# A two-layer graph network on one core: TensorE makes the second layer's query products two steps ahead, and the first layer's edge products three

## The chip, the cores and the metric

The kernel runs on one core of a Trainium2 chip. The metric is device time in microseconds (us), from the start to the end of one execution; lower is better. Times of several runs are given as their median. A core has five engines that work through lists of their own and wait for each other with semaphores: TensorE (PE, matrix products), VectorE (DVE), ScalarE (ACT), GpSimd (POOL) and SyncE (SP, which here issues loads and stores).

## The reference

6250 nodes with 256 features, 200000 edges sorted by their destination `dst`. Both layers are attention over the edges into a node. Layer 0 has 4 heads of 32 and adds a product of the edge attributes to keys and values; layer 1 has one head of 256 and adds a scalar edge weight to the score. Residuals and norms stand behind each, and layer 1 has a feed-forward part too.

```python
# layer 0
e = (ee @ We.T).reshape(-1, HEADS, OUTC)
kj = k[src] + e
alpha = jnp.einsum('ehc,ehc->eh', q[dst], kj) * scale
amax = jax.ops.segment_max(alpha, dst, num_segments=n)
expa = jnp.exp(alpha - amax[dst])
asum = jax.ops.segment_sum(expa, dst, num_segments=n)
msg = (v[src] + e) * (expa / (asum[dst] + 1e-16))[..., None]
out = jax.ops.segment_sum(msg, dst, num_segments=n)
...
# layer 1
scores = jnp.sum(q[dst] * k[src], axis=-1) * scale
scores = scores + (edge_weight[:, None] @ we + be)[:, 0]
seg_max = jax.ops.segment_max(scores, dst, num_segments=n)
exp_s = jnp.exp(scores - seg_max[dst])
denom = jax.ops.segment_sum(exp_s, dst, num_segments=n)
attn = exp_s / jnp.maximum(denom[dst], 1e-12)
out = jax.ops.segment_sum(v[src] * attn[:, None], dst, num_segments=n)
```

## The kernel before

**Phases.** A short planning phase, a pass over the nodes that makes layer 0's rows (`n0`), the edge pass of layer 0, a pass over the nodes between the layers (`n1`), the edge pass of layer 1, and a last pass over the nodes (`n2`). The change lies in the two edge passes, which are one function, `edge(L)`, on every engine, called with L0 and L1.

**Steps and chunks.** An edge pass has 440 steps (NPAIR). A step is one pair of a tile of 512 edges (four groups of 128) and a window of 128 destination nodes; a tile that lies over two windows has two steps. Eight steps (CH) make a chunk, and there are 55 chunks. GpSimd gathers the rows of the source nodes by tile, four indirect DMAs each, up to five tiles ahead of the scores (LEAD), into a ring of 16 tiles. SyncE loads a step's destination row (`dst_row`), query rows (`qw`) and, in layer 0, edge attributes (`ea`) two steps ahead into four places.

**A step's work.**
- one-hot of the edges over the window's nodes (`oht`): ScalarE in layer 0, VectorE in layer 1 (`spread_nodes`, L951)
- PE, `queries`: 12 products of `oht` and `qw` give each edge its query, in one of two buffers in PSUM. A step's products wait until the scores of the step two before are done.
- PE, `bias_products` (layer 1): 4 narrow products, 3 columns each, for the part of the score that depends on the node alone
- PE, `edge_keys` (layer 0): 4 products of the edge attributes `ea` and the weights `w_c`, in one of two buffers. VectorE adds them to the gathered rows (`add_edges`, L960). Those of a step wait until VectorE has added those of the step two before (`added`).
- VectorE, scores: `products` and `scores_of` in layer 0, `dots` in layer 1 (L984, 4 for each step). They wait for the semaphore `q`, which `queries` raises in layer 0, and in layer 1 `bias_products`, behind the queries (in step 1 the other way round).

**A chunk's work.** The softmax over the sorted edges of a chunk is made in one piece, after its eight steps: VectorE masks the scores (`mask_scores`), PE turns them (`turn`, L1413 and L1414), ScalarE copies the penalties (`pen_r`, L729), VectorE scans for the running maxima (`scan_tiles`), and so on by way of `arrange`, `scan_ends`, `carry_back`, `scan_carried`, `turn_back` (L1428), `subtract` and `shrink_first` until the probabilities (`prob`) are there. This runs in the first two steps of the next chunk. In its further steps VectorE weighs the rows of the chunk past (`weigh`), PE sums them over the edges (`back`, 4 products each) and VectorE accumulates (`accumulate`, L1125). The order is by `SUMMED`: in step 2 the sums of step 0, in step 3 those of 1 (and 2 in layer 0), and so on, step 7's last. In layer 0 PE sums step 7 in step 7, and in layer 1 behind the next chunk's turn; VectorE accumulates it at the start of the next chunk in both.

**What sets the order.** The code is written out: each engine's `emit(c, ...)` issues chunk c's work of scoring, mixed with the softmax and sums of the chunk past, in the order in which it stands, and each engine works its list in that order. `par` and `pp` are the two halves of the buffers by chunk. All matmuls go by way of `mm`, so they have one line in the profile (L1331), and are told apart by their tiles: `ps<-qw,oht` queries and bias products, `ps<-w_c,ea` edge products, `ps<-msg,oh` the sums of layer 0, `ps<-rows,oh` those of layer 1. An f32 product is two entries in the profile, so 4 products show as x8.

Of the kernel before, what the change touches and what calls it, by code (L numbers as in the profile page):

```python
# [32 lines left out]
CH = 8  # L33
# [20 lines left out]
def after(eng, sem, value):  # L54

    if not (isinstance(value, int) and value <= 0):
        eng.wait_ge(sem, value)
# [11 lines left out]
def build(nc, a, out):  # L69
    ctx = ExitStack()  # L70
    with ctx:
# [3 lines left out]
        def sem(name):  # L75
            return ctx.enter_context(nc.semaphore(name))
# [175 lines left out]
        def load_row(engine, ap):  # L252

            return nc.values_load_multi_w_load_instructions(ap, engines=[engine])[1]  # L254
# [8 lines left out]
        def slots(name):  # L263
# [8 lines left out]
                  q=sem("n1_qT"), qc=sem("n1_qT_copied"), qk=sem("n1_qk"), high=sem("n1_high"), low=sem("n1_low"), split=sem("n1_split"))  # L272
# [37 lines left out]
        L0, L1 = Layer(), Layer()  # L310
# [18 lines left out]
        def loads_done(L, c, st):  # L329

            return L.loads_before + 16 * (CH // PLACES * c + st // PLACES + 1)

        def more(c, st):

            return not (isinstance(c, int) and CH * c + st >= NPAIR)
# [23 lines left out]
        def q_ps(L, b):  # L359
            if L.H == HEADS:  # L360
                return ps[:, 2 * b, :]
            return ps[:, 2 * b:2 * b + 2, :].rearrange("p k n -> p (k n)")

        def e_ps(b):
            return ps[:, 2 * b + 1, :]
# [961 lines left out]
        def _(pe):  # L1327
            gate = sem("pe_gate")

            def mm(out_, lhsT, rhs, first=True, last=True):  # L1330
                return pe.matmul(out_, lhsT=lhsT, rhs=rhs, start=first, stop=last)  # L1331
# [4 lines left out]
            for gcol in range(SG):  # L1336
                for m in range(gcol + 1):
                    i = mm(ps[:, 0, gcol:gcol + 1], tri[:, :] if m == gcol else ones[:, :], n_win[:, m:m + 1],
                           m == 0, m == gcol)
# [4 lines left out]
            for bank, part in ((1, begun), (2, stepped)):  # L1344
                for gcol in range(SG):
                    i = mm(ps[:, bank, 0:NPAIR], ones[:, :], part[:, gcol, :], gcol == 0, gcol == SG - 1)
# [22 lines left out]
            def edge(L):  # L1369
                s, H, R = L.s, L.H, L.R  # L1370
                slot = {}

                def edge_keys(c, st):
                    c, st = c + st // CH, st % CH
                    g, b = CH * c + st, st % 2
                    if L is L0:
                        after(pe, s["added"], g - 1)
                        pe.wait_ge(s["ld_ea"][st % PLACES], loads_done(L, c, st))
                        for j in range(JT):
                            i = mm(e_ps(b)[:, j * DM:(j + 1) * DM], ea[st % PLACES][:, j * P:(j + 1) * P], w_c[:, :])  # L1380
                        i.then_inc(s["e"], 1)

                def queries_ready(c, st):
                    pe.wait_ge(s["ld_q"][st % PLACES], loads_done(L, c, st))
                    pe.wait_ge(s["oht"], CH * c + st + 1)

                def queries(c, par, st):
                    c, st = c + st // CH, st % CH
                    g, b = CH * c + st, st % 2
                    after(pe, s["score"], g - 1)  # L1390
                    queries_ready(c, st)
                    for j in range(JT):
                        for m in range(3):
                            i = mm(q_ps(L, b)[:, j * L.D:(j + 1) * L.D], oht[st % PLACES][:, j * P:(j + 1) * P],
                                   qw[st % PLACES][:, m * L.QD:m * L.QD + L.D], m == 0, m == 2)
                    if L is L0 or st == 1:
                        i.then_inc(s["q"], 1)

                def bias_products(par, st):

                    if L is L1:
                        for j in range(JT):
                            n = st * JT + j
                            i = mm(qb_ps[par][:, 3 * n:3 * (n + 1)], oht[st % PLACES][:, j * P:(j + 1) * P],
                                   qw[st % PLACES][:, D::D + 1])
                        if st != 1:
                            i.then_inc(s["q"], 1)

                def turn(c):
                    stand_by(pe, gate, s["masked"], c + 1)  # L1410
# [15 lines left out]
                def turn_back(c):  # L1426
                    stand_by(pe, gate, s["full"], c + 1)
                    pe.transpose(turn_ps[:, 2 * P:2 * P + R], full[0:R, :], ident[0:R, 0:R]).then_inc(s["fullT"], 1)  # L1428
# [17 lines left out]
                def emit(c, par, scores, sums):  # L1446
                    past, pp = c - 1, 1 - par
                    if scores and L is L1:
                        slot.update(zip(range(CH * c, CH * c + CH),
                                        load_row(ENGINE.PE, slot_tab[0:1, CH * c:CH * c + CH])))  # L1450
                    if not sums:
                        edge_keys(c, 0)
                        edge_keys(c, 1)
                        queries(c, par, 0)
                    if sums:
                        turn(past)

                    if scores:
                        bias_products(par, 0)
                    if L is L1 and sums and not (isinstance(past, int) and past == 0):  # L1460
                        back(past - 1, par, CH - 1)
                    if scores and L is L0:
                        queries(c, par, 1)
                    if scores and L is L1:
                        queries_ready(c, 1)
                        bias_products(par, 1)
                    if sums:
                        arrange(past)
                    if scores and L is L1:
                        queries(c, par, 1)  # L1470
                    if sums:
                        carry_back(past)
                    if scores:
                        edge_keys(c, 2)
                        queries(c, par, 2)
                    if sums:
                        turn_back(past)
                    if scores:
                        edge_keys(c, 3)
                    if sums:  # L1480
                        shrink_first(past)
                    if scores:
                        bias_products(par, 2)
                    for st in range(2, CH):
                        if scores and more(c, st + 2):
                            edge_keys(c, st + 2)
                        if scores and more(c, st + 1):
                            queries(c, par, st + 1)
                            if st + 1 < CH:
                                bias_products(par, st + 1)  # L1490
                        for r in L.summed[st] if sums and (L is L0 or st < CH - 1) else ():
                            back(past, pp, r)
                    if L is L1 and not scores:
                        back(past, pp, CH - 1)
# [140 lines left out]
```

## Time and profile before

| | us |
|---|---|
| median of 3 runs (5588.3 to 5602.98) | 5591.32 |
| profiled execution, its own time | 5587.52 |
| span of its trace | 5585.4 |
| first turn to last turn of layer 0 (54) | 203.5 to 2447.6 |
| first turn to last turn of layer 1 (52 of them) | 2905.5 to 5162.2 |
| busy: VectorE | 4245.4 (76%) |
| busy: TensorE matmuls | 3964.3 (71%) |
| busy: GpSimd | 3312.7 (59%) |
| busy: ScalarE | 1725.8 (31%) |

Busy shares are means over stages of different kinds. The time between two turns, divided by the chunks in it, is the length of a chunk. The mean granted clock of TensorE is 0.857 of 2.4 GHz; there are two levels, 1.0 and 0.5. In a row of the timeline the first number is the start, the second the duration of the (merged) group, and in square brackets stands the engine's idle time before it and what ended it.

### The profile page before, as it was taken

The numbers are of one execution on the slowest core, as the hardware profiler recorded it, in microseconds if no ns is written. First come the engines' busy times: TensorE is split into PE (matmuls) and PEld (weight loads), VectorE is DVE, ScalarE is ACT, GpSimd is POOL, SyncE is SP. The second block draws the span as 40 slices with busy tenths as digits, with TensorE's granted clock in tenths as the row PEclk, the third lists the DMA queues.
The fourth block names the chain that finished last, engine by engine and source line by source line (L and its number), as shares of the span: only waits on it lengthen the run. The fifth ranks groups of instructions, "written<-read, shape, count | busy, mean of one in ns | idle before, by whom it ended". The sixth has DMA issues, their size and how long they took to land.

```text
span 5585.4 us, 113828 instructions
## 1 busy us (share of the span) xinstructions
PE 3964.3 (71%) x26907; PEld 3283.6 (59%) x26907; DVE 4245.4 (76%) x14417; ACT 1725.8 (31%) x4325; POOL 3312.7 (59%) x3637
## 2 busy tenths in 40 slices
PE   7566666666666666666667777777777777777798
PEld 3455655665665565554456556556555566655687
DVE  7677777777777777776567777777777777777688
ACT  1456666666665666663200000000000000000132
POOL 0666666666666666642476656666666666565355
PEclk9888888888888888888988888888888888888999
DMA  6777777777777777754477777777877767777222
GB/s 175 202 197 197 197 201 197 199 199 197 197 198 195 198 197 201 196 141 114 133 203 195 196 190 192 192 196 192 193 198 193 196 195 193 190 198 189 75 80 68
DMA packets 758590, 1012.64 MB, mean 181 GB/s; under 512 B 208448, under 2 KB 515712, under 8 KB 757936
## 3 DMA queue, kind: packets, MB, share of 16 engines
q1 hardware_dynamic: 466880, 497.63, 35.1%
q0 software_dynamic: 150224, 410.39, 28.4%
q10 hardware_dynamic: 140832, 97.33, 5.6%
q8 instruction: 235, 3.85, 0.3%
q14 instruction: 419, 3.43, 0.2%
HBM read 877.38 MB, written 127.50 MB: 180 GB/s over the span
## 4 chain that ended last, share of the span: by engine, by line
DVE 27%; DVEq 17%; issue 17%; PE 11%; DMA 11%; ACT 6%; POOL 6%; ACTq 3%; SPq 1%; POOLq 1%
PE ps L1331 10%; DMA acc_d<-acc 9%; POOL rows L609 5%; DVE oh L1105 4%; DVEq L254 4%; DVE rows L960 4%; DVE acc L1125 3%; ACT oh L699 3%; DVE prod L984 2%; DVEq L1185 2%; DVEq L1187 2%; DVEq L984 2%; DVE oht L951 2%; ACTq L759 2%; DVEq L1169 2%
## 5 line engine op out<-in xcount | busy, mean ns | idle before, releaser
L609 POOL DMA_INDIRECT rows<-kv_d,src_all x1564 | 1527.4, 977 | 916.2 <-issue 462.0
L609 POOL DMA_INDIRECT rows<-x_d,src_all x1564 | 1497.6, 958 | 912.0 <-issue 450.2
L1331 PE MATMUL ps<-qw,oht 128*128 128x128 bf16 (+2 forms) x12320 | 1262.6, 258 | 25.9 <-DVE oht L951 22.2
L1331 PEld LDWEIGHTS ps<-qw,oht 128*128 128x128 bf16 x12320 | 1068.5, 109 | 245.2 <-issue 39.5
L1331 PE MATMUL ps<-rows,oh 128*128 x3520 | 1020.6, 446 | 169.8 <-DVE oh L1105 145.2
L1331 PEld LDWEIGHTS ps<-rows,oh 128*128 128x128 f32 x3520 | 742.9, 219 | 312.9 <-issue 189.7
L984 DVE SCALAR_TENSOR_TENSOR prod<-rows,ps 128x256 f32<-128x256 f32 x1760 | 638.7, 418 | 377.0 <-PE ps L1331 163.1
L960 DVE TENSOR_TENSOR rows<-rows,ps 128x1024 f32 x440 | 537.2, 1221 | 266.8 <-issue 149.0
L1331 PE MATMUL ps<-msg,oh 128*128 128x132 f32 x3520 | 516.9, 294 | 306.4 <-DVE msg L1100 160.9
L729 ACT ACTIVATE pen_r<-ps 128x128 f32<-128x128 f32 (+1 forms) x110 | 29.9, 272 | 2271.4 <-PE ps L1414 2263.4
L1331 PEld LDWEIGHTS ps<-msg,oh 128*128 128x128 f32 x3520 | 448.9, 198 | 356.6 <-DVE msg L1100 342.9
L1331 PE MATMUL ps<-w_c,ea 128*128 128x128 f32 x3520 | 578.3, 318 | 34.5 <-DMA ea<-in_eaT 34.5
L1331 PEld LDWEIGHTS ps<-w_c,ea 128*128 128x128 f32 x3520 | 525.4, 229 | 43.9 <-issue 34.7
L699 ACT ACTIVATE oh<-iota_row,rel 128x128 f32<-128x128 f32 x1760 | 540.0, 386 | 1.4 <-issue 0.7
L1105 DVE TENSOR_SCALAR oh<-iota_row,rel,prob 128x128 f32<-128x128 f32 x1760 | 485.4, 355 | 1.1 <-issue 0.7
L1125 DVE SCALAR_TENSOR_TENSOR acc<-acc,keep_tab,ps 128x132 f32<-128x132 f32 (+1 forms) x770 | 318.6, 414 | 48.8 <-issue 20.1
L1413 PE MATMUL ps<-ident,biased 128*128 128x128 f32 (+1 forms) x110 | 40.3, 367 | 424.4 <-DVEq L1026 424.4
L972 DVE TENSOR_REDUCE score<-prod 128x16 f32<-128x512 f32 x440 | 302.0, 686 | 44.8 <-issue 10.9
L689 ACT ACTIVATE oht<-dst_row,node_tab 128x512 bf16<-128x512 int32 x440 | 306.8, 708 | 87.6 <-DMA dst_row<-in_dst_row 43.0
L693 ACT ACTIVATE oht<-oht,ones 128x512 bf16<-128x512 bf16 x440 | 311.4, 720 | 27.2 <-issue 1.1
L967 DVE TENSOR_TENSOR prod<-rows,ps 128x512 f32<-128x512 f32 x440 | 298.6, 679 | 14.5 <-issue 10.6
L1100 DVE TENSOR_TENSOR msg<-rows,prob 128x512 f32<-128x512 f32 x440 | 292.2, 685 | 1.7 <-issue 1.3
(218 smaller groups left out, 4419.3 us busy)
## 6 DMA issues: line engine op xcount, KB each, us to landing
dst_row<-in_dst_row SPq DMA_DIRECT2D x880, 256.0 KB
qw<-q_d SPq DMA_DIRECT2D x440, 192.8 KB
acc_d<-acc ACTq DMA_DIRECT2D x440, 128.5 KB
ea<-in_eaT SPq DMA_DIRECT2D x440, 128.0 KB
qw<-q_d SPq DMA_DIRECT2D x440, 96.0 KB
acc_d<-acc ACTq DMA_DIRECT2D x440, 66.0 KB
rows<-kv_d,src_all POOLq DMA_INDIRECT x1564
rows<-x_d,src_all POOLq DMA_INDIRECT x1564
```

Of the source, the lines that this page charges most:

```text
L609: pool.indirect_dma_start(out=L.rows[:, t % SLOTS, j, 0:D], out_offset=None, in_=L.table, in_offset=bass.IndirectOffsetOnAxis(ap=src_all[: ...
L689: act.activation(oht[st % PLACES][:, :], dst_row[st % PLACES][:, :], ACT.Abs, scale=-1.0, bias=node_tab[:, bass.ds(g, 1)])
L693: act.activation(oht[st % PLACES][:, :], oht[st % PLACES][:, :], ACT.Relu, scale=-1.0, bias=ones[:, 0:1])\
L699: act.activation(oh[:, st % OHS, j, :], iota_row[:, :], ACT.Abs, scale=-1.0, bias=rel[par][:, st, j:j + 1])
L960: v.tensor_tensor(kv, kv, e_ps(b).rearrange("p (j n) -> p j n", j=JT).unsqueeze(2) .to_broadcast([P, JT, 2, DM]), ALU.add).then_inc(s["add ...
L967: v.tensor_tensor(half, held(kv_rows, slot[CH * c + st])[:, :, 0:DM], q_ps(L, st % 2).rearrange("p (j n) -> p j n", j=JT), ALU.mult)
L972: v.tensor_reduce(score[par][:, st * JT:(st + 1) * JT, :], prod[:, :, st % 2 * DM:(st % 2 + 1) * DM] .rearrange("p j (h n) -> p j h n", h= ...
L984: i = v.scalar_tensor_tensor(out=prod[:, j, :], in0=x1[:, j, 0:D], scalar=1.0, in1=q_ps(L, b)[:, j * D:(j + 1) * D], op0=ALU.mult, op1=ALU ...
L1100: v.tensor_tensor(m, held(kv_rows, slot.pop(g))[:, :, DM:2 * DM].rearrange("p j (h c) -> p j h c", h=HEADS), prob[par][:, st * JT:(st + 1) ...
L1105: i = v.tensor_scalar(oh[:, st % OHS, j, :], iota_row[:, :], rel[par][:, st, j:j + 1], prob[par][:, st * JT + j, 0:1], ALU.is_equal, ALU.mult)
L1125: v.scalar_tensor_tensor(acc[st % ACCS][:, 0:L.AW], old[:, 0:L.AW], keep_tab[:, bass.ds(g, 1)], agg_ps(L, b), ALU.mult, ALU.add).then_inc( ...
L1331: return pe.matmul(out_, lhsT=lhsT, rhs=rhs, start=first, stop=last)
```

## The change

In `emit` of PE's `edge`, and nowhere else:
- Layer 1: `queries` and `bias_products` of step s+2 are issued in step s, in front of the sums of step s (before: of step s+1). So the queries of the next chunk's steps 0 and 1 are made at the end of a chunk, and `bias_products` of steps 0 and 1 stand together behind the turn. `bias_products` now raises `q` in every step.
- Layer 0: `edge_keys` of step s+3 are issued in step s (before: of s+2), and behind the queries of step s+1, where they stood in front of them. So those of the next chunk's steps 0, 1 and 2 are made in a chunk.

The instructions themselves, their number and the lists of the other engines are the same.

```diff
-                    if L is L0 or st == 1:
+                    if L is L0:
                         i.then_inc(s["q"], 1)
...
-                        if st != 1:
-                            i.then_inc(s["q"], 1)
+                        i.then_inc(s["q"], 1)
...
                         queries(c, par, 0)
+                        if L is L1:
+                            queries(c, par, 1)
                     if sums:
                         turn(past)
-
                     if scores:
                         bias_products(par, 0)
+                        bias_products(par, 1)
                     if L is L1 and sums and not (isinstance(past, int) and past == 0):
                         back(past - 1, par, CH - 1)
                     if scores and L is L0:
                         queries(c, par, 1)
-                    if scores and L is L1:
-                        queries_ready(c, 1)
-                        bias_products(par, 1)
+                        if not sums:
+                            edge_keys(c, 2)
                     if sums:
                         arrange(past)
                     if scores and L is L1:
-                        queries(c, par, 1)
+                        queries(c, par, 2)
                     if sums:
                         carry_back(past)
                     if scores:
-                        edge_keys(c, 2)
-                        queries(c, par, 2)
+                        edge_keys(c, 3)
+                        queries(c, par, 2 if L is L0 else 3)
                     if sums:
                         turn_back(past)
                     if scores:
-                        edge_keys(c, 3)
+                        edge_keys(c, 4)
                     if sums:
                         shrink_first(past)
                     if scores:
                         bias_products(par, 2)
+                        bias_products(par, 3)
                     for st in range(2, CH):
-                        if scores and more(c, st + 2):
-                            edge_keys(c, st + 2)
-                        if scores and more(c, st + 1):
-                            queries(c, par, st + 1)
-                            if st + 1 < CH:
-                                bias_products(par, st + 1)
+                        ahead = st + (1 if L is L0 else 2)
+                        if scores and more(c, ahead):
+                            queries(c, par, ahead)
+                            if ahead < CH:
+                                bias_products(par, ahead)
+                        if scores and more(c, st + 3):
+                            edge_keys(c, st + 3)
                         for r in L.summed[st] if sums and (L is L0 or st < CH - 1) else ():
                             back(past, pp, r)
```

The first place is PE's list in layer 0 at the end of a chunk, from step 7 to the turn. A name in brackets is a semaphore for which the row waits. Before:

```order
L1331 MATMUL ps<-w_c,ea 128x128 [waits ld_ea1,l0_added]
L1331 MATMUL ps<-w_c,ea 128x128 x3
L1331 MATMUL ps<-qw,oht 128x128 [waits l0_oht,ld_q0,l0_score]
L1331 MATMUL ps<-qw,oht 128x128 x11
L1331 MATMUL ps<-msg,oh 128x132 [waits l0_acc,l0_msgp,l0_msg]
L1331 MATMUL ps<-msg,oh 128x132 x3
L1413 MATMUL ps<-ident,biased 128x128 [waits l0_masked]
L1414 MATMUL ps<-ident,pen 128x128
L1331 MATMUL ps<-qw,oht 128x128 [waits l0_oht,ld_q1,l0_score]
```

After the change:

```order
L1331 MATMUL ps<-qw,oht 128x128 [waits l0_oht,ld_q0,l0_score]
L1331 MATMUL ps<-qw,oht 128x128 x11
L1331 MATMUL ps<-w_c,ea 128x128 [waits ld_ea2,l0_added]
L1331 MATMUL ps<-w_c,ea 128x128 x3
L1331 MATMUL ps<-msg,oh 128x132 [waits l0_acc,l0_msgp,l0_msg]
L1331 MATMUL ps<-msg,oh 128x132 x3
L1412 MATMUL ps<-ident,biased 128x128 [waits l0_masked]
L1413 MATMUL ps<-ident,pen 128x128
L1331 MATMUL ps<-qw,oht 128x128 [waits l0_oht,ld_q1,l0_score]
```

The edge products moved behind the queries and are now those of the place `ld_ea2` (step 2 of the next chunk) instead of `ld_ea1` (step 1); the sums and the turn follow them.

The second place is PE's list in layer 1, in steps 1 and 2 of a chunk, from the first queries behind `arrange` to the first sums; `ISA` rows load the address of a slot for the sums, and the place `ld_q0` to `ld_q3` tells the step of the queries (1, 2, 3, then 4 at `ld_q0`). Before:

```order
L1331 MATMUL ps<-qw,oht 128x256 [waits l1_oht,ld_q1,l1_score]
L1331 MATMUL ps<-qw,oht 128x256 x11
L1331 MATMUL ps<-carry,sel_ht 32x64 [waits l1_carries]
L1331 MATMUL ps<-qw,oht 128x256 [waits l1_oht,ld_q2,l1_score]
L1331 MATMUL ps<-qw,oht 128x256 x11
L1428 MATMUL ps<-ident,full 128x32 [waits l1_full]
L1331 MATMUL ps<-shrink_d,first_oh 128x1 [waits l1_so_in]
L1331 MATMUL ps<-qw,oht 128x3 x4
L1331 MATMUL ps<-qw,oht 128x256 [waits l1_oht,ld_q3,l1_score]
L1331 MATMUL ps<-qw,oht 128x256 x11
L1331 MATMUL ps<-qw,oht 128x3 x4
L1331 ISA [waits l1_acc,l1_msg]
```

After the change:

```order
L1331 MATMUL ps<-qw,oht 128x256 [waits l1_oht,ld_q2,l1_score]
L1331 MATMUL ps<-qw,oht 128x256 x11
L1331 MATMUL ps<-carry,sel_ht 32x64 [waits l1_carries]
L1331 MATMUL ps<-qw,oht 128x256 [waits l1_oht,ld_q3,l1_score]
L1331 MATMUL ps<-qw,oht 128x256 x11
L1427 MATMUL ps<-ident,full 128x32 [waits l1_full]
L1331 MATMUL ps<-shrink_d,first_oh 128x1 [waits l1_so_in]
L1331 MATMUL ps<-qw,oht 128x3 x8
L1331 MATMUL ps<-qw,oht 128x256 [waits l1_oht,ld_q0,l1_score]
L1331 MATMUL ps<-qw,oht 128x256 x11
L1331 MATMUL ps<-qw,oht 128x3 x4
L1331 ISA [waits l1_acc,l1_msg]
```

The queries between `arrange` and the turn back are those of steps 2 and 3 instead of 1 and 2, and in front of the first sums stand those of step 4 instead of 3.

## Rows read from the trace of the kernel before

**Rows 1.** Stages: us, busy time of each engine (and instructions), granted clock, DMA share, GB/s

```profile
200.00:2600.00 2400.00, 1562.26 (x12906) 1411.33 (x12906) 1875.99 (x4274) 1492.12 (x3594) 1514.10 (x1569) 0.84 0.74 191
...
2900.00:5300.00 2400.00, 1828.83 (x10859) 1435.72 (x10858) 1800.56 (x7979) 57.42 (x207) 1430.15 (x1509) 0.86 0.73 187
```

**Rows 2.** VectorE in order of time, layer 0, around a chunk boundary

```profile
1533.91 1.22 DVE L960 TENSOR_TENSOR rows<-rows,ps 128x1024 f32 x1 [0.59 <-PE ps L1331]
...
1556.71 1.22 DVE L960 TENSOR_TENSOR rows<-rows,ps 128x1024 f32 x1 [0.40 <-issue]
...
1559.50 0.42 DVE L1035 TENSOR_TENSOR_SCAN fwd<-pen_r,ps 128x128 f32<-128x128 f32 x1
```

**Rows 3.** TensorE in order of time, same stretch

```profile
1535.79 2.99 PE L1331 MATMUL ps<-msg,oh 128*128 128x132 f32 x16 [1.68 <-DVE msg L1100]
1538.57 1.92 PE L1331 MATMUL ps<-w_c,ea 128*128 128x128 f32 x8
...
1551.79 1.05 PE L1331 MATMUL ps<-w_c,ea 128*128 128x128 f32 x8
...
1558.40 0.48 PE L1413 MATMUL ps<-ident,biased 128*128 128x128 f32 x1 [3.93 <-DVEq L1026]
...
1565.12 2.08 PE L1331 MATMUL ps<-w_c,ea 128*128 128x128 f32 x8
1566.99 1.37 PE L1331 MATMUL ps<-qw,oht 128*128 128x128 bf16 x12
```

**Rows 4.** ScalarE in order of time, same stretch

```profile
1559.12 0.28 ACT L729 ACTIVATE pen_r<-ps 128x128 f32<-128x128 f32 x1 [8.29 <-PE ps L1414]
```

**Rows 5.** Waits in layer 1: who for whom, us in total, times, longest

```profile
DVE prod L984 <- PE ps L1331: 158.0, 101, 2.3
```

**Rows 6.** VectorE in order of time, one chunk of layer 1

```profile
3535.23 0.48 DVE L951 TENSOR_SCALAR oht<-dst_row,node_tab 128x512 bf16<-128x512 int32 x1
...
3539.34 0.42 DVE L984 SCALAR_TENSOR_TENSOR prod<-rows,ps 128x256 f32<-128x256 f32 x1 [1.33 <-PE ps L1331]
...
3540.71 0.52 DVE L951 TENSOR_SCALAR oht<-dst_row,node_tab 128x512 bf16<-128x512 int32 x1
...
3546.53 0.48 DVE L1125 SCALAR_TENSOR_TENSOR acc<-acc_scaled,keep_tab,ps 128x257 f32<-128x257 f32 x1
3549.10 0.42 DVE L984 SCALAR_TENSOR_TENSOR prod<-rows,ps 128x256 f32<-128x256 f32 x1 [2.09 <-PE ps L1331]
...
3563.70 0.42 DVE L984 SCALAR_TENSOR_TENSOR prod<-rows,ps 128x256 f32<-128x256 f32 x1 [0.55 <-issue]
```

**Rows 7.** TensorE in order of time, same chunk of layer 1

```profile
3537.29 0.24 PE L1428 MATMUL ps<-ident,full 32*128 32x32 f32 x1 [2.26 <-DVEq L1075]
...
3538.58 2.93 PE L1331 MATMUL ps<-qw,oht 128*128 128x3 bf16 x20
3542.68 3.79 PE L1331 MATMUL ps<-rows,oh 128*128 x8 [1.17 <-DVE oh L1105]
...
3548.47 1.99 PE L1331 MATMUL ps<-rows,oh 128*128 x8
3550.29 1.57 PE L1331 MATMUL ps<-qw,oht 128*128 128x256 bf16 x16
```

**Rows 8.** A stage of that chunk, columns as in the first group

```profile
3538.00:3540.00 2.00, 1.94 (x13) 1.54 (x14) 0.67 (x4) 0.14 (x1) 1.43 (x2) 0.50 0.67 239
```

**Rows 9.** TensorE in layer 0, sums at the low clock

```profile
1489.95 2.07 PE L1331 MATMUL ps<-msg,oh 128*128 128x132 f32 x8
```

**Rows 10.** The stage behind the turn at 1558.40, columns as above

```profile
1558.40:1561.00 2.60, 1.97 (x14) 1.64 (x14) 2.37 (x9) 1.17 (x3) 1.89 (x2) 0.50 0.57 146
```

**Rows 11.** Layer 0's turns: duration ns min/median/max, first and last start us

```profile
L1413 PE MATMUL ps<-ident,biased x54: 327/474/478, 203.5 to 2447.6; 128*128 128x128 f32 x54
```

**Rows 12.** Waits: VectorE's in layer 0, and TensorE's for edge attributes

```profile
DVE rows L960 <- PE ps L1331: 51.8, 84, 1.0
...
PE ps L1331 <- DMA ea<-in_eaT: 34.5, 8, 20.2
```


## Prediction

> **What bounds the kernel now.** I split the span into stages first [rows 1]. The edge passes of the two layers take most of it. In the first layer's stretch VectorE (DVE) is busy 1876 of 2400 us, in the second's 1801, the matmuls of TensorE (PE) 1562 and 1829, and no engine is full. That is the picture of short dependent steps, in which it matters who waits for whom and not who is busiest.
>
> So next, one chunk boundary of the first layer in order of time [rows 2 to 4]. The reader is to see that DVE's list has no slack here and PE's has. DVE adds the edge products of the new chunk's step 0 from 1556.71 to 1557.93, and by 1559.50 it has masked the scores, multiplied, accumulated and begun the scan. PE has idled 3.93 us when it turns the masked scores at 1558.40. ScalarE copies the penalties out of that turn from 1559.12 to 1559.40, and the scan starts 0.10 us behind the copy. PE makes nobody wait, but nothing is to spare either: what delays the turn by more than 0.1 us delays the scan, and with it all that follows on DVE.
>
> Then who waited for whom in the second layer [rows 5]: DVE stood 158.0 us, 101 times, before its dot products with PE named. One chunk shows where [rows 6]: 1.33 us at 3539.34 (step 2) and 2.09 at 3549.10 (step 4). A dot product that waits for nobody has 0.55 us before it (3563.70), so the real waits are 0.78 and 1.54 us in a chunk.
>
> **The change in the second layer.** The query products of step s+2 instead of s+1 stand in front of the sums of step s. At 3549.10 DVE waited for the products of step 4, which PE made behind the sums of 3542.68 [rows 7]. These took 3.79 us, since the granted clock was 0.50 there, 1.2 GHz [rows 8]; the same sums took 1.99 at 3548.47. Moved ahead, the products of step 4 wait for their one-hots, done at 3541.23 (3540.71 + 0.52), and the sums come behind them. Two outcomes, by the clock:
> - Low clock, as before. 12 products and 4 bias products lie between 2.34 us (16/20 of the row with 20) and 2.93 (all of it); 2.64, the middle, as the bias products left out are the narrow ones. The sums then end at 3541.23 + 2.64 + 3.79 = 3547.66. DVE accumulates them at 3546.53 today, so it waits 1.13 us there. Step 4 starts at 3547.66 + 0.48 + 0.55 = 3548.69, 0.41 earlier than today: the wait has changed its place, and that is nearly all.
> - High clock: 3541.23 + 1.57 + 1.99 = 3544.79, ahead of the accumulation. Step 4 starts at 3546.53 + 0.48 + 0.55 = 3547.56, 1.54 earlier.
>
> The 0.78 us before step 2 stay: its signal comes behind its bias products, and these still stand behind a small product that waits for DVE. Ahead of that a new wait is possible. The products of step 3 now stand before the turn back of 3537.29 and can start at 3535.71, when the one-hots of step 3 are done (3535.23 + 0.48). At the high clock they end by 3537.28 (1.57 for 16 is the upper bound for 12), no delay. At the low one 12 of the 20 take 1.76 to 2.93 us; with the middle, 2.35, the turn back comes at 3538.06, 0.77 late, and the probabilities behind it as well. PE now idles ahead of these products where it worked before, so some chunks will meet them at the low clock; say half: 0.41 gained against 0.38 lost, **second layer 0**. Its ends over 53 chunks: -82 us (1.54 in each) and +19 (0.77 - 0.41 in each). In steps 5 to 7 DVE does not wait for PE today, so nothing is to be had there. The bias products of step 1, now ahead of the sums of step 7, are four narrow matmuls under a scan that does not wait for these sums: 0.
>
> **The change in the first layer.** Edge products come three steps ahead instead of two, and behind the query products. The order of PE's rows at a chunk boundary shows what this does. Before the turn there now stand the query products of the next chunk's step 0, **then the edge products of its step 2, then the sums of step 7**. Edge products have two buffers; step 2 takes that of step 0, and so they wait until DVE has added step 0 of the new chunk, at 1557.93. Behind them on PE are queued the sums and the turn; for the sums waits DVE's accumulation ahead of the scan, for the turn the scan. At the low clock:
> - edge products, 4 matmuls: 1.87 us until the next group starts (1565.12 to 1566.99) [rows 3]
> - the sums of step 7, 4 matmuls: 2.07 long [rows 9], of which 0.2 overlap the next group, as with the edge products (2.08 long, 1.87 apart): 1.87
> - the turn to the end of ScalarE's copy: 1558.40 to 1559.40, 1.00.
>
> 1557.93 + 1.87 + 1.87 + 1.00 = 1562.67 instead of 1559.50: 3.17 us. At the high clock, with 1.05 (1551.79) for each of the two groups, 1561.03, so at most 1.53 us.
> Which clock? It was 0.50 from the turn on [rows 10], and over 54 boundaries the turn's first half took 474 ns in the median, with 327 and 478 as the ends [rows 11]: most are low already. Of that idle time PE loses the sums that stood ahead of it, so it stops about a microsecond earlier than 1554.47 (1558.40 - 3.93) and starts at 1557.93, after some 4.5 us instead of 3.93. I take low.
> 55 chunks have 54 boundaries, and at the first there are no sums to hold up, so 1.3 us (1557.93 + 1.87 + 1.00 = 1560.80). 53 x 3.17 + 1.3 = **169 us lost**. DVE has nothing to fill the time with, since it works its list in order.
>
> A gain that would pay for it is not there. DVE stood 51.8 us, 84 times, before its edge additions with PE named [rows 12], that is 0.62 each, about the 0.55 at which nobody is waited for: at most 84 x 0.07 = 6 us. Loads of edge attributes keep their place on SyncE's queue, so each has a step less to land in. PE waited for them 34.5 us in all [rows 12], 20.2 of it once. A late one moves sums that DVE takes a step later; I put 0 to +10 there and take 0.
>
> PE could escape by running what is ready. Its row at 1535.79 says no: it stood 1.68 us before those sums, while the edge products behind them, whose buffer had been free since 1535.13 (1533.91 + 1.22), came at 1538.57 [rows 2, 3]. The Trainium skill, TensorE: Matmul & The Clock Gate, section "Part 3: Packing small matmuls — row/col tiling", has it so too: matmuls start and end in program order, and only weight loads are pulled ahead. By that rule the first layer loses what is worked out above; were it wrong, its term would be 0 and the sum 5591 us.
>
> **Sum.** 5587.5 us (the profiled execution's own time; its span is 5585.4) + 169 + 0 = 5756.5. The median of the runs, 5591.3, is 3.8 above the profiled one: **5760 us**, 3% slower.
>
> **Rivals.**
> - The second layer gains its whole 82 us and the first loses as above: 5678. For it: the waits are there, 158 us. Against: at the low clock they only move. 0.09.
> - PE's clock stays high over the first layer's boundaries: at most 53 x 1.53 = 81 lost, 5672 with the second layer at 0. Against: the turns' median of 474 ns, with a shorter gap. 0.04.
> - Both new waits of the second layer in every chunk, and late edge loads: 5760 + 19 + 10 = 5789, or somewhat more where they meet. 0.12.
> - Faster. The first layer is paced by its gathers, so that DVE would wait for rows later in a chunk by as much as it now waits early. This decides if the gathers of a chunk take its 42.3 us (54 turns from 203.5 to 2447.6 [rows 11]). GpSimd is busy 1514 of 2400 us [rows 1], 27 us in a chunk, so 15 us are missing, of which waits between two gathers are a part. Then the second layer alone would count: 5591 - 82 = 5509. 0.04.
> - It gives as much as it takes, within 0.3% (17 us, about what a measurement here can tell from no change): 5591. It needs the high clock in both layers at once, 81 against 82. 0.03.
>
> **How the numbers follow.** The forecast has the remaining 0.68. The range reaches from the full gain of the second layer (5678) to beyond the case with every new wait (5789), since these may meet: 5675 to 5810. Outside lie the faster case, the unchanged one, the high clock and a few per cent above. Slower by over 0.3%: 0.93; same 0.03; faster 0.04.
>
> **What would show it.** In the first layer: chunks of 45.5 us instead of 42.3; once a chunk a wait of about 3 us on DVE, before the accumulation or the scan, with PE or ScalarE named; on PE an idle time of 4 to 5 us before edge products and none before the turn. In the second: the 2.09 us before step 4 gone, and about 1 us before the accumulation of L1125 in its stead. I am wrong if the turn follows the masked scores as closely as before, or if the second layer's chunks are shorter by over 1 us.

## The result, and the profile after

The changed kernel takes **5741.8 us** (median of 8 runs, 5738.2 to 5748.6), the kernel before 5591.7 (8 runs beside them): a ratio of 1.0268, 95% interval 1.0257 to 1.0280. It is 2.7% slower. The forecast was 5760.

The profiled execution took 5741.3 us, its span is 5738.8, 153.4 longer than before. The first turn of each pass and the last one give the split. In this kernel the turn has line L1412.

After, the turns of layer 0 and of layer 1: duration in ns (min, median, max), first and last start in us.

```profile
L1412 PE MATMUL ps<-ident,biased x55: 272/421/421, 205.4 to 2643.8; 128*128 128x128 f32 x55
...
L1412 PE MATMUL ps<-ident,biased x54: 297/400/405, 3022.5 to 5357.9; 128*32 128x128 f32 x54
```

The first row counts all 55 turns of layer 0, the last one behind the last chunk too. The kernel before has 55 as well: the one at 2447.6, which the table of times gives as the last, is the 54th, and one more follows at 2486.2. Over the same 53 intervals as before [rows 11], from the first turn to the 54th at 2605.20, it took 2399.8 us instead of 2244.1: **45.28 us a chunk instead of 42.34, +155.7 us**. Over 52 intervals of layer 1 it took 2294.0 instead of 2300.9: **-6.9 us**. The rest is small: +1.9 ahead of the first turn, +3.7 between the passes, -0.9 at the end.

After, the two stretches by engine. Columns as in [rows 1].

```profile
205.43:2605.20 2399.77, 1544.50 (x12351) 1396.49 (x12350) 1775.36 (x3869) 1424.33 (x3392) 1476.75 (x1513) 0.84 0.70 185
...
3022.50:5316.50 2294.00, 1739.52 (x10453) 1329.65 (x10454) 1741.55 (x7748) 37.82 (x156) 1417.84 (x1483) 0.84 0.76 194
```

In layer 0 VectorE is now busy 74% of the stretch where it was 79% (1771.7 us of the 2244.1 before). Its work has not changed (1775.4 us), so the new time is idle time of VectorE, and the next view has to say behind whom.

**One chunk boundary of layer 0.** After, VectorE and TensorE in order of time, around the turn that answers to the one of [rows 2 to 4]. First VectorE:

```profile
1558.73 1.22 DVE L960 TENSOR_TENSOR rows<-rows,ps 128x1024 f32 x1 [0.40 <-issue]
...
1560.54 0.69 DVE L967 TENSOR_TENSOR prod<-rows,ps 128x512 f32<-128x512 f32 x1 [0.19 <-issue]
1563.88 0.35 DVE L1125 SCALAR_TENSOR_TENSOR acc<-acc,keep_tab,ps 128x132 f32<-128x132 f32 x1 [2.66 <-PE ps L1331]
1564.69 0.42 DVE L1035 TENSOR_TENSOR_SCAN fwd<-pen_r,ps 128x128 f32<-128x128 f32 x1 [0.45 <-ACT pen_r L729]
```

TensorE:

```profile
1560.01 2.08 PE L1331 MATMUL ps<-w_c,ea 128*128 128x128 f32 x8 [5.08 <-DVE rows L960]
1561.88 1.97 PE L1331 MATMUL ps<-msg,oh 128*128 128x132 f32 x8
1563.64 0.42 PE L1412 MATMUL ps<-ident,biased 128*128 128x128 f32 x1
```

The reader is to see the chain. VectorE's edge addition ends at 1559.95, TensorE has idled 5.08 us for it and starts the edge products at 1560.01, then the sums, then the turn. VectorE meanwhile reaches its accumulation and stands 2.66 us before it, and 0.45 more before the scan. From the end of the edge addition to the scan (1559.95 to 1564.69) it takes 4.74 us; before it took 1.57 (1557.93 to 1559.50, [rows 2]).

**Where VectorE waited in layer 0.** Before and after, waits over the 53 intervals (us in all, times, longest). Before:

```profile
DVE rows L960 <- issue: 145.4, 250, 1.0
...
DVE rows L960 <- SPq L467: 55.9, 93, 1.0
DVE rows L960 <- PE ps L1331: 50.2, 81, 1.0
```

After:

```profile
DVE rows L960 <- issue: 193.3, 330, 1.0
DVE acc L1125 <- PE ps L1331: 133.2, 52, 2.7
...
DVE rows L960 <- SPq L467: 44.5, 72, 1.0
DVE fwd L1035 <- ACT pen_r L729: 21.1, 53, 0.8
...
DVE rows L960 <- PE ps L1331: 13.7, 22, 1.0
```

The two new waits make 133.2 + 21.1 = 154.3 us of the 155.7. The rows on L960, ahead of the edge additions, tell what three steps of lead were worth: their sum is 251.5 us before (145.4 + 55.9 + 50.2) and 251.5 after. Only the releaser named has changed: what stood under TensorE's name now stands under "issue", at the same 0.6 us each. The earlier products gave nothing.

**Layer 1.** Before and after, VectorE's waits over the 52 intervals. Before:

```profile
DVE prod L984 <- PE ps L1331: 159.2, 102, 2.3
DVE prod L984 <- issue: 127.5, 222, 1.0
...
DVE prod L984 <- SPq L467: 55.0, 93, 0.9
```

After:

```profile
DVE prod L984 <- issue: 158.4, 275, 1.0
...
DVE prod L984 <- PE ps L1331: 71.6, 60, 1.7
...
DVE prod L984 <- SPq L467: 47.2, 82, 0.9
DVE below L1084 <- PE ps L1427: 33.1, 40, 1.1
...
DVE acc L1125 <- PE ps L1331: 12.5, 24, 1.0
```

Before the dot products it is 341.7 us in all, then 277.2: 64.5 gained. (The row with TensorE's name alone fell by 87.6. But a dot product that no longer waits for TensorE still has its 0.55 us, and turns up in the row "issue".) Most of it is taken back: 33.1 by a wait for the turn back (`below`), 12.5 by one before the accumulation, 6.9 by a longer wait before the scan behind the turn, and VectorE's own busy time is 4.8 us longer. The turn of layer 1 takes 400 ns in the median (second row of the turns above) where it took 298, and the granted clock in the microsecond from its start is 0.57 in the mean of the 52 chunks, where it was 0.82: it is now mostly made at the low clock.

One chunk of it, after, VectorE:

```profile
3743.61 0.21 DVE L1084 TENSOR_TENSOR below<-biased,ps 128x32 f32<-128x32 f32 x1 [0.34 <-PE ps L1427]
...
3753.26 0.48 DVE L1125 SCALAR_TENSOR_TENSOR acc<-acc_scaled,keep_tab,ps 128x257 f32<-128x257 f32 x1 [0.64 <-PE ps L1331]
3754.29 0.42 DVE L984 SCALAR_TENSOR_TENSOR prod<-rows,ps 128x256 f32<-128x256 f32 x1 [0.55 <-issue]
```

TensorE in the same chunk:

```profile
3747.33 2.80 PE L1331 MATMUL ps<-qw,oht 128*128 128x256 bf16 x16 [2.39 <-DVE oht L951]
3749.99 3.22 PE L1331 MATMUL ps<-rows,oh 128*128 x8
```

Step 4's products (3747.33) now come ahead of the sums (3749.99), with a granted clock of 0.50 over the products and 0.61 over the sums, which take 3.22 us ([rows 7] has 3.79 and 1.99). In this chunk the wait has gone over from the dot products, which have their 0.55, to the accumulation in front of them. Over all 52 intervals only a fifth of it has: the idle time before step 4's first dot product fell from 1.76 us in the mean to 0.57, 62 us in all, and the accumulation took back 12.5.

### The profile page after: what moved, and what is told of

Same layout as the page of the kernel before. It is cut to its first block, busy times and chain, and to the rows that moved or that the text cites. A ratio compares the mean times of both kernels' runs of the same rounds, so it can differ in the third digit from the quotient of the medians.

```text
span 5738.8 us, 113773 instructions
## 1 busy us (share of the span) xinstructions
PE 4039.3 (70%) x26907; PEld 3307.2 (58%) x26907; DVE 4258.2 (74%) x14417; ACT 1726.7 (30%) x4325; POOL 3307.9 (58%) x3637
## 3 DMA queue, kind: packets, MB, share of 16 engines
q1 hardware_dynamic: 466880, 497.63, 34.5%
## 4 chain that ended last, share of the span: by engine, by line
DVE 27%; DVEq 18%; issue 16%; PE 15%; DMA 10%; POOL 5%; ACT 5%; ACTq 2%; SPq 1%; POOLq 1%
PE ps L1331 13%; DMA acc_d<-acc 8%; DVE oh L1105 5%; POOL rows L609 4%; DVE rows L960 4%; DVE acc L1125 3%; DVEq L254 3%; DVEq L1169 3%; DVEq L1187 2%; DVE prod L984 2%; ACT oh L699 2%; DVEq L984 2%; DVEq L1185 2%; DVE oht L951 2%; DVEq L960 2%
## 5 line engine op out<-in xcount | busy, mean ns | idle before, releaser
L1331 PE MATMUL ps<-qw,oht 128*128 128x128 bf16 (+2 forms) x12320 | 1284.6, 260 | 360.4 <-DVE oht L951 350.9
L1331 PEld LDWEIGHTS ps<-qw,oht 128*128 128x128 bf16 x12320 | 1028.8, 109 | 618.5 <-DVE prod L984 395.5
L1331 PE MATMUL ps<-w_c,ea 128*128 128x128 f32 x3520 | 656.8, 344 | 640.7 <-DVE rows L960 610.5
L1331 PE MATMUL ps<-rows,oh 128*128 x3520 | 973.2, 430 | 20.7 <-issue 16.8
L1331 PEld LDWEIGHTS ps<-w_c,ea 128*128 128x128 f32 x3520 | 557.3, 241 | 720.1 <-DVE rows L960 679.2
L1331 PEld LDWEIGHTS ps<-rows,oh 128*128 128x128 f32 x3520 | 727.2, 215 | 145.2 <-issue 29.0
L960 DVE TENSOR_TENSOR rows<-rows,ps 128x1024 f32 x440 | 537.3, 1221 | 264.7 <-issue 200.2
L1331 PEld LDWEIGHTS ps<-msg,oh 128*128 128x128 f32 x3520 | 475.2, 210 | 14.0 <-DVE msg L1100 9.9
L704 ACT ACTIVATE oh<-oh,ones 128x1024 f32<-128x1024 f32 x275 | 268.9, 978 | 19.2 <-issue 0.3
```

The source lines that it names most:

```text
L960: v.tensor_tensor(kv, kv, e_ps(b).rearrange("p (j n) -> p j n", j=JT).unsqueeze(2) .to_broadcast([P, JT, 2, DM]), ALU.add).then_inc(s["add ...
```

## Experiments

My theory: the loss is the one group of edge products at layer 0's chunk end, because TensorE works in order and the sums and the turn are queued behind it; the second layer's new order moves waits and is worth little. The rivals: that the second layer's part loses as well, that it is the lead of three steps and not the place that costs, and that the price is the low clock and not the order.

**1. The second layer's part alone.** From the changed kernel, the edge products are put back:

```diff
-                        if not sums:
-                            edge_keys(c, 2)
...
-                        edge_keys(c, 3)
+                        edge_keys(c, 2)
...
-                        edge_keys(c, 4)
+                        edge_keys(c, 3)
...
+                        if scores and more(c, st + 2):
+                            edge_keys(c, st + 2)
...
-                        if scores and more(c, st + 3):
-                            edge_keys(c, st + 3)
```

> The second layer's part alone; the first layer's list as before. Theory (the loss is all in the first layer, and the second layer's wait only changes places): 5575 to 5600 us, no clear change from before. Rival (the second layer's new order costs or gains much, and the first layer covers it): over 5620 or under 5540 us.

5581.2 us, ratio 0.9967 (0.9955 to 0.9980). Chunks 42.31 us in layer 0 and 44.18 in layer 1. The loss is not here; the part by itself is a third of a per cent faster.

**2. The first layer's part alone.** The same lines the other way round, on the kernel before:

```diff
+                        if not sums:
+                            edge_keys(c, 2)
...
-                        if scores and more(c, st + 2):
-                            edge_keys(c, st + 2)
...
+                        if scores and more(c, st + 3):
+                            edge_keys(c, st + 3)
```

> The first layer's part alone; the second layer's list as before. Theory: the whole loss, 5735 to 5765 us. Rival (both parts lose): 5640 to 5700.

5752.4 us, ratio 1.0282 (1.0268 to 1.0296). Chunks 45.27 and 44.25. The whole loss is here.

**3. That group behind the turn**, all else as in the change, so that the other seven steps keep their lead of three:

```diff
                         queries(c, par, 1)
-                        if not sums:
-                            edge_keys(c, 2)
+                        edge_keys(c, 2)
...
-                        if scores and more(c, st + 3):
+                        if scores and st < CH - 1 and more(c, st + 3):
                             edge_keys(c, st + 3)
```

> The whole change, but the edge products of the next chunk's step 2 stand behind the turn and the queries of step 1, and no longer in front of the sums of step 7; all other edge products stay three steps ahead. Theory (only what is queued at the boundary behind those edge products costs): 5575 to 5605, no wait before the accumulation at the start of a chunk. Rival (edge products behind the queries in every step make the sums or the loads late): 5650 or more.

5580.2 us, ratio 0.9977 (0.9967 to 0.9987); chunks 42.27 and 44.14. In this kernel TensorE's turn in order of time, and then VectorE's edge addition and scan:

```profile
1555.94 0.47 PE L1412 MATMUL ps<-ident,biased 128*128 128x128 f32 x1 [4.02 <-DVEq L1026]
```

```profile
1554.25 1.22 DVE L960 TENSOR_TENSOR rows<-rows,ps 128x1024 f32 x1 [0.40 <-issue]
...
1557.05 0.42 DVE L1035 TENSOR_TENSOR_SCAN fwd<-pen_r,ps 128x128 f32<-128x128 f32 x1
```

From the end of the addition (1555.47) to the scan it is 1.58 us again, and no wait is shown before the scan. Seven groups in eight come three steps ahead and cost nothing. It is the place of the eighth.

**4. That group between the sums and the turn**, so that only the turn is queued behind it:

```diff
-                        if scores and more(c, st + 3):
+                        if scores and st < CH - 1 and more(c, st + 3):
                             edge_keys(c, st + 3)
...
+                    if scores and more(c, CH + 2):
+                        edge_keys(c, CH + 2)
```

> The whole change, but at the end of a first-layer chunk the sums of step 7 stand in front of the edge products, and only the turn stands behind them. Theory by the terms of the sum: edge products 1.87 us at the low clock and the turn to the copy 1.0, from the addition's end: 1557.93 + 2.87 = 1560.80 instead of 1559.50, so 1.3 us in each of 54 chunks, 70 us: 5640 to 5680. If the turn is not held by edge products, only the accumulation by the sums: 5590. If the edge products alone make all of the loss: 5740.

5657.0 us, ratio 1.0114 (1.0098 to 1.0129); layer 0's chunks 43.60, 1.25 us longer than before. From the end of the edge addition to the scan it takes 2.86 us in the mean of the 53 boundaries with sums, where the terms of the sum give 1.87 + 1.00 = 2.87, and VectorE waits before the scan alone, no longer before the accumulation. With one group of 1.87 us in front of the turn the loss is less than half of the change's. So it goes by what stands in the queue ahead of the turn, as the sum had it.

**5. That group alone moved, on the kernel before**: 4 matmuls a chunk go ahead of the sums of step 7, and all the others keep their place.

```diff
-                        edge_keys(c, 2)
+                        if not sums:
+                            edge_keys(c, 2)
...
+                        if scores and st == CH - 1 and more(c, CH + 2):
+                            edge_keys(c, CH + 2)
```

> The kernel before, with one group moved: the edge products of the next chunk's step 2 stand in front of the sums of step 7, and all else is as before. Theory: the same loss as the first layer's whole part (ratio 1.028), since that one place makes it: 5735 to 5765. Rival (the other steps' edge products count too): well under 5720.

5766.9 us, ratio 1.0319 (1.0306 to 1.0332), just over the range; chunks 45.57. One group is enough for the whole loss. It loses 16 us more in layer 0 than experiment 2, and most of that is a wait before VectorE's products, for the queries, that experiment 2 does not show among its waits. VectorE's waits here, over all but the last microsecond of the 53 intervals:

```profile
DVE acc L1125 <- PE ps L1331: 130.5, 52, 2.7
...
DVE prod L967 <- PE ps L1331: 10.6, 49, 0.6
```

**6. The clock's share.** The change, with 18 more matmuls, whose results nobody reads, ahead of the edge products at layer 0's chunk ends, so that TensorE idles less there:

```diff
+                def fill(n):
+                    for _ in range(n):
+                        mm(ps[:, 7, 400:512], ident[:, :], ident[:, 0:112])
...
+                            if L is L0 and st == CH - 1:
+                                fill(18)
                             edge_keys(c, st + 3)
```

> The whole change, with 18 idle matmuls (identity times identity into PSUM that nobody reads) in front of the edge products at each first-layer chunk's end, to keep TensorE at work through the gap. Theory (half of the loss is the low clock): the groups behind run at the high clock, 1.05 + 1.05 + 1.00 or less in place of 1.87 + 1.87 + 1.00, so 1.6 us less in each of 54 chunks: 5640 to 5675. If the clock does not matter there, or the gap is too long all the same: 5735 to 5750.

5639.6 us, ratio 1.0096 (1.0081 to 1.0110), at the lower end of what was expected. It is 51.9 us above the kernel before beside it, where the change was 150.1 above: 98 us gained, with more work. Its boundary, TensorE in order of time:

```profile
1504.05 4.22 PE L1331 MATMUL ps<-ident 128*128 128x112 f32 x36
1509.27 1.16 PE L1331 MATMUL ps<-w_c,ea 128*128 128x128 f32 x8 [1.00 <-DVE rows L960]
1510.27 1.07 PE L1331 MATMUL ps<-msg,oh 128*128 128x132 f32 x8
1511.17 0.27 PE L1412 MATMUL ps<-ident,biased 128*128 128x128 f32 x1
```

TensorE idles 1.00 us where it idled 5.08. The edge products take 1.16 us instead of 2.08, the sums 1.07 instead of 1.97, the turn 0.27 instead of 0.42. Layer 0's chunks are 43.45 us, 1.11 over those of before and 1.83 under those of the change. From the end of the edge addition to the scan it takes 2.76 us in the mean of the 53 boundaries instead of 4.60, 1.84 less: the gain lies at the boundary and not elsewhere in the chunk. The price of the queue is there at the high clock too; at the clock that the change has there, low at most boundaries, it is 2.6 times as much (2.94 against 1.11).

**7 and 8. The clock in layer 1.** If the waits before the dot products come from the low clock, idle matmuls should remove them in either order. 8, 8 and 12 more matmuls in each chunk, on the kernel before and on that of experiment 1. The second number of `fill` is the part of PSUM that they write to; the 12 first wait for an accumulation by VectorE. On the kernel before:

```diff
+                    if sums and scores and L is L1:
+                        fill(8, 4)
                     if sums:
                         turn_back(past)
...
+                            if sums and L is L1 and st == 2:
+                                fill(8, 4)
+                            if sums and L is L1 and st == CH - 1:
+                                pe.wait_ge(s["acc"], CH * past + CH - 2)
+                                fill(12, 5)
```

> The kernel before, with idle matmuls in the second layer alone: 8 behind the queries of step 2, 8 behind those of step 3 and 12 at a chunk's end. Theory (the wait before step 4's dot products comes from the low clock, not from the order): 1.54 us and part of the 0.78 before step 2 saved in each of 53 chunks, 5490 to 5525. If the order makes the wait: 5580 to 5600, or more, if the idle matmuls are late themselves.

> The second layer's part alone with idle matmuls in its gaps (8 behind the carried-back products, 8 in front of the queries ahead of the first sums, 12 at a chunk's end). Theory: at the high clock the order is worth little, so about the same as the kernel before with idle matmuls, 5490 to 5525. If the new order is what counts once the clock is high: 30 us or more under that kernel.

5546.7 us, ratio 0.9923 (0.9911 to 0.9936), on the kernel before, and 5547.8, 0.9932 (0.9919 to 0.9944), with the second layer's new order. The two agree: with these matmuls in, the order makes no difference. They stand in other places in the two kernels, and the clock is not high everywhere (below), so what the order is worth at the high clock alone is not shown. The wait before step 4 goes with the matmuls as it goes with the order: over 52 intervals the idle time before its first dot product is 0.57 us in the mean in both kernels, as in the change, and 1.76 in the kernel before. But 5490 to 5525 us were expected, 65 to 100 less, and 41 less came. VectorE's waits in the first of them, over a stretch as long as 52 intervals (2835 to 5095):

```profile
DVE prod L984 <- issue: 132.6, 230, 1.0
...
DVE prod L984 <- SPq L467: 78.2, 135, 0.9
DVE prod L984 <- PE ps L1331: 58.9, 52, 1.5
...
DVE below L1084 <- PE ps L1428: 31.3, 35, 2.3
```

Before the dot products 341.7 us became 269.7, a gain of 72; the turn back took 31 of it. Two chunks of this kernel on TensorE show why it is late in some of them:

```profile
4001.63 3.44 PE L1331 MATMUL ps<-ident 128*128 128x112 f32 x16
4005.00 0.24 PE L1428 MATMUL ps<-ident,full 32*128 32x32 f32 x1
...
4044.90 1.93 PE L1331 MATMUL ps<-ident 128*128 128x112 f32 x16
4047.31 0.24 PE L1428 MATMUL ps<-ident,full 32*128 32x32 f32 x1 [0.48 <-DVEq L1075]
```

The granted clock over these two groups of idle matmuls, columns as in [rows 1]:

```profile
4001.63:4005.00 3.37, 3.37 (x17) 3.26 (x16) 2.37 (x9) 0.20 (x1) 1.87 (x2) 0.53 0.44 142
4044.90:4046.80 1.90, 1.90 (x18) 1.75 (x16) 1.67 (x9) 0.00 (x0) 1.42 (x2) 1.00 0.90 181
```

In the second chunk the clock is 1.00, 2.4 GHz, the 8 idle matmuls take 1.93 us, and the turn back waits for VectorE. In the first it is 0.53, nearly all at 1.2 GHz; the same matmuls take 3.44 us and stand in the turn back's way. Ahead of both TensorE had idled 2.44 us, before the carry's return.

**9 and 10. The 8 in that gap**, ahead of `carry_back`, with the rest as in 7 and 8:

```diff
+                    if sums and scores and L is L1:
+                        fill(8, 4)
                     if sums:
                         carry_back(past)
...
-                    if sums and scores and L is L1:
-                        fill(8, 4)
```

> The kernel before with the idle matmuls of the second layer as in the earlier run (8 behind the queries of step 3, 12 at the chunk's end), but the first 8 pairs in front of the carry's return, in the gap in which PE idles 2.4 us, in place of behind the queries of step 2. In the earlier run VectorE still waited 31 us in 35 chunks for the turn back, which in those chunks stood behind matmuls at the low clock. Theory: it is the clock that falls in this gap; with the gap filled the turn back is never late, and the 31 us come back: 5510 to 5528 us, second-layer chunks near 42.9 us. Rival: those 8 pairs merely stand in the way wherever they are, or the gap was not the cause: 5538 to 5560 us, chunks 43.4 or more.

> The second layer's part of the change alone, with the same idle matmuls at the same three places (8 pairs in front of the carry's return, 8 behind the bias products of step 3, 12 at the chunk's end). Theory: the order is worth under 5 us either way once the clock stays high, as in the pair of runs before: 5508 to 5530 us. Rival: with the turn back no longer late, queries two steps ahead shorten the waits before the dot products further and this one is faster than its sister by over 10 us.

With the order of before: **5528.1 us, ratio 0.9897 (0.9882 to 0.9912)**, the fastest version of all, 1% under the kernel before, with layer 1's chunks at 43.16 us. No wait for the turn back is left. Of its 31 us 16 came back before the dot products:

```profile
DVE prod L984 <- issue: 128.8, 225, 1.0
...
DVE prod L984 <- PE ps L1331: 87.7, 74, 1.7
DVE prod L984 <- SPq L467: 69.2, 118, 0.9
```

With the new order it was 5553.5, ratio 0.9945 (0.9931 to 0.9958). Both expectations missed that. One chunk of it, TensorE:

```profile
4043.51 1.66 PE L1331 MATMUL ps<-qw,oht 128*128 128x256 bf16 x12 [2.12 <-DVE oht L951]
4044.96 3.43 PE L1331 MATMUL ps<-ident 128*128 128x112 f32 x16
4048.32 0.29 PE L1331 MATMUL ps<-carry,sel_ht 1*32 1x64 f32 x2
```

In this order the queries of step 2 stand ahead of the carry's return and wait 2.12 us for their one-hots, so the gap that I filled lay behind them in the one kernel and ahead of them in the other. Here the idle matmuls hold up the carry, at a granted clock of 0.54 (4044.96 to 4048.32). VectorE's wait for it over 52 intervals:

```profile
DVE carry_p L1066 <- PE ps L1331: 31.9, 34, 1.0
```

Filling is itself an edit of the order.

## Why the prediction was right, step by step

- **Layer 0, the chain.** Shown. The three terms of the sum make 4.74 us, and 4.74 is what the quoted boundary measures, 3.17 over before. That it fits to the last digit is luck: the edge products took their 1.87, but the sums 1.76 where 1.87 was put, and the sum left out the 0.06 us before the edge products and the step from the copy to the scan (from the turn's start to the scan 1.05, where it had 1.00). The idle time before the edge products (5.08) and none before the turn are as announced; the wait splits into 2.66 before the accumulation and 0.45 before the scan.
- **Layer 0, the clock.** 168 of the 169 us were forecast for the 53 boundaries with sums and 155.7 measured, 2.94 a chunk instead of 3.17. The step that was off is "I take low" for all boundaries. Counted over the 53 boundaries with sums, by the turns' durations, 36 are low at the turn and take 4.74 us in the mean from the edge addition to the scan, just as worked out; 17 have the high clock there (272 to 287 ns) and take 4.29. Experiment 6 measures the high end by itself: 1.11 us a chunk, under the bound of 1.53.
- **TensorE works in order.** By the rule of the Trainium skill, TensorE: Matmul & The Clock Gate, section "Part 3: Packing small matmuls — row/col tiling", matmuls start and end in program order; the trace agrees, with the sums and the turn at 1561.88 and 1563.64 directly behind edge products that were released at 1559.95. Experiments 3 to 5 show it by the time.
- **No gain at the edge additions.** "At most 6 us" was 0.0: 251.5 us before and after. Late loads of edge attributes did not come either: TensorE waited 28.9 us for them where it was 34.5.
- **Layer 1: 0 with ends of -82 and +19.** -6.9 us, near the forecast in part by luck. The two effects named are there: the wait before step 4 is gone, and the turn back came late. But both were sized too small, and the errors cancel. The gain was put at 0.41 us a chunk, with 1.13 of the 1.54 coming back before the accumulation; measured are 1.19 off step 4 and 0.24 back (12.5 us over 52 chunks; 0.64 in the quoted one), so 0.95. The loss was put at 0.38; the turn back alone was late in 40 of 52 chunks, by 0.83, which is 0.64 a chunk, and the longer wait before the scan and VectorE's longer busy time, which the forecast did not have, take 0.22 more.
- **The rivals.** The paced-by-gathers case, in which layer 0 would not lose, fell with experiment 2. High clock at every boundary was what experiment 6 made by hand, and with the change as it is a third of the boundaries are so at the turn. The whole 82 us of layer 1 did not come in any order without added matmuls.

Open: why layer 1's turn is now mostly at the low clock, and how much of layer 1's gain is more than a difference between chips and runs. Its chunks are shorter by 0.07 to 0.13 us in the change and in experiments 1 and 3, that is 4 to 7 us, and these two are 12 and 13 us under the kernel before.

## What to carry to other kernels

Before work is moved ahead on an engine that runs in order, look up what frees the buffer it writes, and then list what stands behind it in the queue: here four matmuls waited for VectorE's newest result, and behind them stood the very result that VectorE needed next. A lead that is harmless in seven steps can cost all in the eighth, where the loop's boundary puts a dependency chain in that place; so move it for each place apart, and leave out the one. And when an engine's waits are added up, subtract what a step has before it when it waits for nobody (0.55 us here): it stays when the wait goes.

## What the runs showed of the hardware

- Added matmuls that compute nothing made this kernel faster by 1.0% (experiment 9), and the changed one by 1.7% (98 of 5742 us, experiment 6). Over layer 1's 52 intervals the mean granted clock rose from 0.86 to 0.95 with them, for more matmul work in less time.

```profile
2857.80:5102.00 2244.20, 1902.95 (x13365) 1606.39 (x13366) 1737.38 (x7748) 37.80 (x156) 1419.02 (x1484) 0.95 0.75 199
```

- Behind an idle time of the same length, 2.44 us, the clock was low in one chunk and high in the next of the same kernel (experiment 7: granted 0.53 and 1.00, 3.44 and 1.93 us for the same 16 entries).
